# Two token tiles and the first value weights loaded from a second DMA queue, in an eight-core transformer block

## The chip, the cores and the metric

The kernel runs on all eight cores of one Trainium2 chip, without any exchange between them. A core has five engines with an instruction stream each: TensorE (PE) multiplies matrices, VectorE (DVE), ScalarE (ACT) and GpSimd (POOL) work on tiles, and SyncE (SP) in this kernel only issues DMAs. The metric is the device time of one execution on the slowest core, in microseconds (us).

## The reference

The computation is one block of attention and a gated feed-forward layer in float32, with layer norms around both:

```
x = x + layernorm(attention(layernorm(x), W_Q, W_K, W_V, W_O))
x = x + layernorm(ffn(layernorm(x), w1, w3, w2))
```

Here x is 2 x 1024 x 512, attention is causal with 16 heads of 128, and the feed-forward layer has 1365 hidden columns with weights cut to three values (`ternary_quant`). The part that matters below is the first layer norm of x and the first three projections: `q`, `k` and `v` are `einsum` products of the normed x with the weights of a head.

## The kernel before

Four cores share one of the two batches. Each core loads all 1024 tokens of its batch, as eight tiles `xin[:, n, :]` of 128 tokens x 512 floats (256 KB each), and computes keys and values for all of them and queries for its own 256 tokens. Every float32 operand is split into a rounded high part and a low part (`x_hi`, `x_lo`, `first_v_hi`, `first_v_lo` and so on), so that a product takes three matmuls. After this beginning the kernel loops over 16 heads and then runs the feed-forward layer.

The order of the work is written out by hand for each engine, in one function per engine. An engine takes its instructions strictly in that order, and waits on semaphores that the others raise. The beginning goes like this, for token tile n:

- SP issues `load_x(n)` (L449), which lands 256 KB in `xin[:, n, :]` and raises `s_xin[n]`. In between it issues `load_first_v` (L483: the first values' weights, two halves of 256 KB, tile `raw_v`) and `load_first_kq` (L465: the first key and query weights, tile `raw_kqo`).
- DVE computes `x_statistics` (L778 and L781), POOL the reciprocal root of the variance (L553 and L556), and DVE norms the tile (`early_norm`, L785; ACT does it for tiles 4 and 5, L640).
- PE transposes the normed tile (`x_transpose`, L1068), ACT takes the high part (`x_hi`, L645) and DVE the low part (`x_lo`, L800).
- PE multiplies values (L1115) for tiles 0 to 3, and then the first keys (L1085), which need tiles 0 to 7 in part.

VectorE's own order at the beginning matters most for what follows:

```
x_statistics(0, 2)
x_statistics(2, 1)
early_norm(0)
early_norm(1)
x_statistics(3, 1)
x_lo(0)
x_lo(1)
early_norm(2)
early_norm(3)
first_v_lo(0)
first_v_lo(1)
```

`x_statistics(0, 2)` waits for tiles 0 and 1, runs both L778, then both L781. PE has 13 and then 5 matmuls of an identity matrix (`keep_busy`, L1054) at the very beginning, ahead of and between the first transposes. ACT begins with a load of its function table.

Of the kernel before, what the change touches and what calls it, by code (L numbers as in the profile page):

```python
# [22 lines left out]
P = 128  # L23
# [11 lines left out]
HK = KT // QT  # L35
# [151 lines left out]
def block_kernel(nc, x, xq, mask_in, wkqo, wv, w1, w3, w2, out):  # L187
    ctx = ExitStack()
    with ctx:
        def sem(name):  # L190
            return ctx.enter_context(nc.semaphore(name))
# [11 lines left out]
        def part(tensor, taken, *shape):  # L203

            n = 1
            for s in shape:
                n *= s
            names = "abcd"[:len(shape)]
            sizes = {names[i]: shape[i] for i in range(1, len(shape))}
            taken[0] += n  # L210
            return tensor[:, taken[0] - n:taken[0]].rearrange(f"p ({' '.join(names)}) -> p {' '.join(names)}", **sizes)
# [17 lines left out]
        xin = part(tern_f32, [0], KT, D)  # L229
# [22 lines left out]
        def sbuf(name, *shape):  # L252
            whole = (slice(None),) * (1 + len(shape))
            return ctx.enter_context(nc.sbuf_tensor(name, [P, *shape], F32))[whole]

        raw_kqo, raw_v = sbuf("raw_kqo", 3 * D), sbuf("raw_v", C * 2 * E)
# [34 lines left out]
        s_xin = [sem(f"s_xin{n}") for n in range(KT)]  # L291
# [12 lines left out]
        s_v0_in = [sem(f"s_v0_in{n}") for n in range(2)]  # L304
# [39 lines left out]
        def full(op):  # L344

            return USE[op] + 1
# [5 lines left out]
        def half_of(k):  # L352
            return slice(k * HALF, (k + 1) * HALF)
# [30 lines left out]
        def raw_kq(n):  # L384

            return probs[:, 0:2 * D] if n == 1 else raw_kqo[:, 0:2 * D]

        def v_half(half):

            return slice(half * C // 2 * 2 * E, (half + 1) * C // 2 * 2 * E)  # L390
# [50 lines left out]
        def g_bank(i):  # L441
            cols = up_cols(i)
            return tp[i % 2][:, 0:cols.stop - cols.start].rearrange("p (m q) -> p m q", q=P)

        @block.sync
        def _(sp):
            def load_x(n):
                tile = HK - 1 - n if n < HK else n
                sp.dma_start(xin[:, n, :], x[tile * P:(tile + 1) * P, :]).then_inc(s_xin[n], 16)  # L449

            def block_rows(g):

                return slice((HK - 1 - g) * OWN, (HK - g) * OWN), slice(g * OWN, (g + 1) * OWN)

            def load_kq(n):

                if n == 2:
                    sp.wait_ge(s_k0, 1)
                    sp.wait_ge(s_kq, 1)
                elif n > 2:  # L460
                    sp.wait_ge(s_kq, n)
                sp.dma_start(raw_kq(n), wkqo[n, :, 0:2 * D]).then_inc(s_kq1_in if n == 1 else s_kq_in, 16)

            def load_first_kq(half):
                sp.dma_start(raw_kqo[:, half_of(half)], wkqo[0, :, half_of(half)]).then_inc(s_kq0_in[half], 16)  # L465

            def load_o(n):

                if n > 1:
                    sp.wait_ge(s_o, n - 1)  # L470
                sp.dma_start(raw_kqo[:, 2 * D:3 * D], wkqo[n, :, 2 * D:3 * D]).then_inc(s_o_in, 16)

            def load_v(pair):

                if pair == 1:
                    for half in s_v0:
                        sp.wait_ge(half, 1)
                elif pair:
                    sp.wait_ge(s_v, pair - 1)
                sp.dma_start(raw_v, wv[pair]).then_inc(s_v_in, 16)  # L480

            def load_first_v(half):
                sp.dma_start(raw_v[:, v_half(half)], wv[0, :, v_half(half)]).then_inc(s_v0_in[half], 16)  # L483

            for n in range(4):
                load_x(n)
            for half in range(2):
                load_first_v(half)
            for n in range(4, 6):
                load_x(n)  # L490
            load_first_kq(0)
            for n in range(6, KT):
                load_x(n)
            load_first_kq(1)
            sp.dma_start(mask[:, :], mask_in).then_inc(s_mask, 16)
            load_kq(1)
            load_v(1)
            load_o(1)

            sp.wait_ge(s_blank, HK)  # L500
            for g in range(HK):
                sp.dma_start(mask_low[g * OWN:(g + 1) * OWN, g * P:(g + 1) * P], mask_in[0:OWN, 0:P]
                             ).then_inc(s_mask_low, 16)

            sp.dma_start(raw_tern[:, MC:MC + W3_FIRST, :], w3[:, 0:W3_FIRST, :]).then_inc(s_w_in[1], 16)
            load_kq(2)
            sp.dma_start(raw_tern[:, MC + W3_FIRST:2 * MC, :], w3[:, W3_FIRST:MC, :]).then_inc(s_w_in[1], 16)
            load_v(2)
            for h in range(HEADS - 1):
                load_o(h + 2)  # L510
                if h + 3 < HEADS:
                    load_kq(h + 3)
                if h == 0:
                    sp.wait_ge(s_rows, HK)
                    sp.dma_start(raw_tern[:, 0:MC, :], w2).then_inc(s_w_in[2], 16)
                if h == 3:
                    sp.wait_ge(s_abs, 2 * MC)
                    sp.dma_start(raw_tern[:, 0:MC, :], w1).then_inc(s_w_in[0], 16)
                if h % 2 and (h + 5) // 2 < PAIRS:
                    load_v((h + 5) // 2)  # L520
                if h == HEADS - 3:

                    sp.wait_ge(s_v, PAIRS - 1)
                    for g in range(HK):
                        rows, here = block_rows(g)
                        sp.dma_start(x_res[here, 0, :], xq[rows, :]).then_inc(s_res, 16)
                    sp.dma_start(x_res[:, 1, :], xq[P:ROWS, :]).then_inc(s_res, 16)

            sp.wait_ge(s_acc, full(("Q", LAST, 0)))
            for n, pieces in enumerate((slice(0, UPS * 2), slice(UPS * 2, MC))):  # L530
                sp.dma_start(raw_w2t[:, pieces, :], w2[:, pieces, :]).then_inc(s_w2_again[n], 16)
            sp.wait_ge(s_fin, 1)
            for g in range(HK):
                rows, here = block_rows(g)
                sp.dma_start(out[rows, :], fin[here, 0, :]).then_inc(s_out, 16)
            sp.wait_ge(s_fin, 2)
            sp.dma_start(out[P:ROWS, :], fin[:, 1, :]).then_inc(s_out, 16)
            sp.wait_ge(s_out, 16 * (1 + HK))
# [95 lines left out]

        @block.scalar
        def _(act):
            def x_norm(n):

                act.wait_ge(s_xshift, SCALAR_NORMS.index(n) + 1)
                nc.scalar.activation(xin[:, n, :], xin[:, n, :], ACT.Identity, bias=x_shift[:, n:n + 1],  # L640
                                     scale=x_rstd[:, n:n + 1]).then_inc(s_xn, 1)
# [21 lines left out]
            def result_hi(op):  # L663
                act.wait_ge(s_acc, full(op))
                hi, _, src = result_places(op)
                nc.scalar.activation(hi, src, ACT.Copy, scale=SCALE if op[0] == "Q" else 1.0).then_inc(s_acc_hi, 1)  # L666
# [20 lines left out]
            x_hi(2)  # L687
            x_hi(3)
            x_norm(4)
            x_norm(5)  # L690
            first_kq_hi(0)
            x_hi(4)
# [12 lines left out]
            for h in range(HEADS):  # L705
                for op in scalar_steps(h):
# [10 lines left out]
                    elif op[0] == "T":  # L717
                        n = 3 * h + op[2]
                        act.wait_ge(s_t, n + 1)
                        nc.scalar.activation(t_places(h, op[2])[0], t_bank(op[2]), ACT.Copy).then_inc(s_t_hi, 1)  # L720
                    elif is_z(op):

                        act.wait_ge(s_acc, full(op))
                        nc.scalar.activation(zt[:, op[1] % 2, 0, z_cols(op)], z_bank(op)[:, 0, z_cols(op)], ACT.Copy
                                             ).then_inc(s_z_hi, 1)
                    elif op[0] == "Y":
                        act.wait_ge(s_y, C * op[1] + op[2] + 1)
                        hi, _, main, _ = y_places(op)
                        nc.scalar.activation(hi, main, ACT.Copy).then_inc(s_y_hi, 1)  # L729
                    elif op[0] == "X":  # L730
                        x1_hi(0)
                    elif op[0] == "kq":
                        kq_hi(op[1])
                    elif op[0] == "o":
                        o_hi(op[1])
                    elif op[0] == "v":
                        v_hi(op[1])
                    elif op[0] == "nat":
                        rows_hi(op[2])
                    else:  # L740
                        result_hi(op)
# [694 lines left out]
```

## Time and profile before

| what | us |
|---|---|
| median of 3 timed runs (lowest to highest) | 359.74 (359.37 to 360.33) |
| the profiled execution, slowest core | 359.8 |
| its span, core 6, first to last instruction | 357.9 |
| spans of the eight cores | 356.8 to 357.9 |
| PE busy of the span | 347.4 (97%) |
| DVE, ACT, POOL busy | 263.3, 158.2, 93.6 |

The span is what the trace covers; 1.9 us of the profiled execution lie outside it. PE is busy for 97% of the span, so nearly all that can be gained or lost by a change of loads lies in the few microseconds in which PE is not yet working on the block.

### The profile page before, as it was taken

How to read it: one execution, taken by the hardware profiler on the slowest of the kernel's cores; microseconds unless marked ns; L12 is line 12 of the kernel's file. 1: busy time of each engine (PE TensorE's matmuls, PEld its weight loads, DVE VectorE, ACT ScalarE, POOL GpSimd, SP SyncE). 2: the span in 40 equal slices, each digit the busy share in tenths (PEclk: the TensorE clock that was granted, in tenths of full speed). 3: DMA queues.
4: the chain of work that ended last, by engine and by line, in shares of the span. 5: the costliest groups of instructions: out<-in, count | busy, mean ns of one | idle time of the engine just before them, and what ended most of it. 6: DMA issues, size and time to landing. Idle time of an engine off the chain costs nothing.

```text
span 357.9 us, 5533 instructions; the slowest of 8 cores (356.8 to 357.9 us)
## 1 busy us (share of the span) xinstructions
PE 347.4 (97%) x2126; PEld 309.1 (86%) x2126; DVE 263.3 (74%) x563; ACT 158.2 (44%) x333; POOL 93.6 (26%) x83
## 2 busy tenths in 40 slices
PE   6899999999999999999999999999999999999993
PEld 6888989898989898889988998889898989978882
DVE  4974495879774766856697779776977758878983
ACT  1484672446236533644363635363437245333320
POOL 3362841241224032304222403240243101211000
PEclk9999999999999999999999999999999999999998
DMA  6997385120394120212022201211031200920001
GB/s 172 330 275 200 92 264 148 59 76 14 90 302 113 57 88 7 82 60 89 2 68 79 55 34 60 88 31 59 1 90 38 52 0 13 280 65 0 0 2 59
DMA packets 9098, 32.14 MB, mean 90 GB/s; under 512 B 1136, under 2 KB 1264, under 8 KB 8304
## 3 DMA queue, kind: packets, MB, share of 16 engines
q1 hardware_dynamic: 9072, 31.79, 29.8%
q8 instruction: 17, 0.28, 0.3%
q14 instruction: 9, 0.07, 0.1%
HBM read 31.26 MB, written 0.52 MB: 89 GB/s over the span
## 4 chain that ended last, share of the span: by engine, by line
PE 92%; DVE 3%; DMA 2%; POOL 1%; issue 1%; ACT 0%; SPq 0%; POOLq 0%; DVEq 0%
PE score L1085 12%; PE accum L1085 12%; PE accum L1115 12%; PE score L1137 9%; PE accum L1097 6%; PE tp L1202 6%; PE score L1340 4%; PE tp L1155 4%; PE accum L1250 3%; PE tp L1250 3%; PE accum L1366 3%; PE tp L1204 3%; PE accum L1177 2%; PE score L1177 2%; DMA ternary_f<-x 2%; PE accum L1228 2%
## 5 line engine op out<-in xcount | busy, mean ns | idle before, releaser
L577 POOL TENSOR_TENSOR w_kqo<-raw_kqo,w_kqo 128x512 fp32r<-128x512 f32 x16 | 20.7, 1295 | 129.7 <-ACT w_kqo L654 129.7
L714 ACT ACTIVATE probs<-score,small 128x512 f32<-128x512 f32 x48 | 32.8, 686 | 48.3 <-DVE small L914 33.1
L1115 PE MATMUL accum<-w_v,tokens 128*128 128x256 f32 x384 | 50.7, 286 | 0.0
L1085 PE MATMUL score<-tokens,w_kqo 128*128 128x512 f32 x192 | 47.9, 398 | 0.0
L1115 PEld LDWEIGHTS accum<-w_v,tokens 128*128 128x128 f32 x384 | 47.3, 191 | 0.2 <-issue 0.2
L1085 PE MATMUL accum<-tokens,w_kqo 128*128 128x512 f32 x192 | 46.4, 390 | 0.0
L1085 PEld LDWEIGHTS accum<-tokens,w_kqo 128*128 128x128 f32 x192 | 36.0, 188 | 7.7 <-DVE w_kqo L795 0.2
L1085 PEld LDWEIGHTS score<-tokens,w_kqo 128*128 128x128 f32 x192 | 34.9, 188 | 6.7
L567 POOL TENSOR_TENSOR w_kqo<-raw_kqo,w_kqo 128x1024 fp32r<-128x1024 f32 x14 | 33.6, 2400 | 13.9 <-ACT w_kqo L650 13.9
L1137 PE MATMUL score<-keys,qt 128*128 128x512 f32 x144 | 35.8, 391 | 0.1
L587 POOL TENSOR_TENSOR w_v<-raw_v,w_v 128x1024 fp32r<-128x1024 f32 x7 | 16.8, 2406 | 61.3 <-ACT w_v L661 61.3
L1202 PE MATMUL tp<-by_rows 128*128 128x512 f32 (+1 forms) x116 | 31.8, 339 | 0.0
L1137 PEld LDWEIGHTS score<-keys,qt 128*128 128x128 f32 x144 | 26.5, 188 | 5.6 <-DVE keys L810 0.5
L1097 PE MATMUL accum<-tokens,w_kqo 128*128 128x256 f32 x192 | 26.7, 288 | 0.0
L1204 PE MATMUL tp<-by_rows 128*128 128x256 f32 (+1 forms) x116 | 26.7, 249 | 0.0
L810 DVE TENSOR_TENSOR keys<-score,keys 128x512 fp32r<-128x512 f32 x16 | 11.1, 692 | 20.6 <-ACT keys L666 20.6
L932 DVE TENSOR_TENSOR by_rows<-tp,by_rows 128x512 fp32r<-128x512 f32 x32 | 22.0, 688 | 5.2 <-ACT by_rows L720 5.2
L1097 PEld LDWEIGHTS accum<-tokens,w_kqo 128*128 128x128 f32 x192 | 23.8, 189 | 0.4 <-issue 0.4
L810 DVE TENSOR_TENSOR values<-accum,values 128x512 fp32r<-128x512 f32 x16 | 11.0, 690 | 17.3 <-ACT values L666 17.3
L729 ACT ACTIVATE y_rows<-tp 128x256 fp32r<-128x256 f32 x29 | 11.2, 385 | 27.8 <-PE tp L1204 27.8
L1202 PEld LDWEIGHTS tp<-by_rows 128*128 128x128 f32 x116 | 21.8, 188 | 1.5
L666 ACT ACTIVATE values<-accum 128x512 fp32r<-128x512 f32 x16 | 9.5, 602 | 29.9 <-PE accum L1115 29.9
(165 smaller groups left out, 719.0 us busy)
## 6 DMA issues: line engine op xcount, KB each, us to landing
raw_kqo<-wkqo SPq DMA_DIRECT2D x14, 512.0 KB, 3.6
ternary_f<-w SPq DMA_DIRECT2D x2, 2816.0 KB, 11.5
raw_kqo<-wkqo SPq DMA_DIRECT2D x18, 256.0 KB, 2.7
raw_v<-wv SPq DMA_DIRECT2D x7, 512.0 KB, 3.6
ternary_f<-x SPq DMA_DIRECT2D x8, 256.0 KB, 7.1
ternary_f<-w SPq DMA_DIRECT2D x1, 1536.0 KB, 11.2
tokens_f<-w SPq DMA_DIRECT2D x1, 1536.0 KB, 8.7
ternary_f<-w SPq DMA_DIRECT2D x1, 1280.0 KB, 8.3
```

What stands on the lines that cost most here:

```text
L567: nc.gpsimd.tensor_tensor(w_kqo[:, n % 2, 1, 0:2 * D], raw_kq(n), f32(w_kqo[:, n % 2, 0, 0:2 * D]), ALU.subtract).then_inc(s_kq, 1)
L577: nc.gpsimd.tensor_tensor(w_kqo[:, n % 2, 1, 2 * D:3 * D], raw_kqo[:, 2 * D:3 * D], f32(w_kqo[:, n % 2, 0, 2 * D:3 * D]), ALU.subtract).th ...
L714: nc.scalar.activation(probs[:, PLACES[n]:PLACES[n] + HALF], score[n][:, :], ACT.Exp, bias=negmax[:, t:t + 1], scale=1.0 if n == 1 else -1 ...
L810: nc.vector.tensor_tensor(lo, src, f32(hi), ALU.subtract).then_inc(s_acc_free, 1)
L932: nc.vector.tensor_tensor(lo, t_bank(op[2]), f32(hi), ALU.subtract).then_inc(s_t_free, 1)
L1085: ins = nc.tensor.matmul(bank(op)[:, :], w_kqo[:, head % 2, a, c * E:(c + 1) * E], xnt[:, b, c, half_of(half)], start=(c == 0 and n == 0), ...
L1097: ins = nc.tensor.matmul(dst, w_kqo[:, head % 2, a, D + c * E:D + (c + 1) * E], own[:, b, c, :, 0:OWN], start=(c == 0 and n == 0), stop=(c ...
L1115: ins = nc.tensor.matmul(bank(op)[:, k * 2 * E:(k + 1) * 2 * E], xnt[:, a, c, q_tile(2 * part + k)], w_v[:, pair % 2, b, c * 2 * E:(c + 1) ...
L1137: ins = nc.tensor.matmul(score[tile + half][:, :], qt[:, a, q_tile(tile)], kt[:, b, half_of(half)], start=(n == 0), stop=(n == 2))
L1202: nc.tensor.matmul(sums[:, :, first:P], x_rows[:, 0, j, q_tile(c)], p[:, :, q], start=(j == 0), stop=False)
L1204: ins = nc.tensor.matmul(sums[:, 0:2, first:P], x_rows[:, 1, j, q_tile(c)], p[:, 0:2, q], start=False, stop=(j == HK - 1))
L1250: ins = nc.tensor.matmul(bank(op)[:, :], zt[:, h % 2, a, z_tile(t)], w_kqo[:, (h + 1) % 2, b, 2 * D:3 * D], start=(n == 0), stop=(n == 2))
```

## The change

The loads of token tiles 2 and 3 and of the two halves of the first values' weights are issued by ScalarE, at the top of its program. SyncE issues the others in their old order, without these four. The bytes, the destinations and the semaphores stay as they are.

```
-            for n in range(4):
-                load_x(n)
-            for half in range(2):
-                load_first_v(half)
-            for n in range(4, 6):
-                load_x(n)
+
+            for n in (0, 1, 4, 5):
+                load_x(sp, n)
             load_first_kq(0)
             for n in range(6, KT):
-                load_x(n)
+                load_x(sp, n)
...
         @block.scalar
         def _(act):
+            def load_first_v(half):
+                act.dma_start(raw_v[:, v_half(half)], wv[0, :, v_half(half)]).then_inc(s_v0_in[half], 16)
+
+            for n in range(2, 4):
+                load_x(act, n)
+            for half in range(2):
+                load_first_v(half)
```

SyncE's rows at the beginning of its program before: each row is a line, an operation, what it writes and reads, and how often. Tiles of x stand as ternary_f<-x.

```order
L445 UNCONDITIONAL_BRANCH
L449 DMA ternary_f<-x 128x512 x4
L483 DMA raw_v<-wv 128x512 x2
L449 DMA ternary_f<-x 128x512 x2
L465 DMA raw_kqo<-wkqo 128x512
L449 DMA ternary_f<-x 128x512 x2
L465 DMA raw_kqo<-wkqo 128x512
```

And SyncE's in the changed kernel, where the same function stands on other lines:

```order
L449 UNCONDITIONAL_BRANCH
L447 DMA ternary_f<-x 128x512 x4
L465 DMA raw_kqo<-wkqo 128x512
L447 DMA ternary_f<-x 128x512 x2
L465 DMA raw_kqo<-wkqo 128x512
```

The first row of four holds tiles 0, 1, 4 and 5 now, where it held 0 to 3; the two loads of raw_v are gone from this engine, and what stood behind them moves up.

ScalarE's rows at the beginning of its program before:

```order
L635 UNCONDITIONAL_BRANCH
L645 ACT_TABLE_LOAD
L645 ACTIVATE tokens<-tp 128x4x128 x2
L676 ACTIVATE w_v<-raw_v 128x512 x2
L645 ACTIVATE tokens<-score 128x4x128 x2
```

And ScalarE's in the changed kernel:

```order
L629 UNCONDITIONAL_BRANCH
L447 DMA ternary_f<-x 128x512 x2
L632 DMA raw_v<-wv 128x512 x2
L647 ACT_TABLE_LOAD
L647 ACTIVATE tokens<-tp 128x4x128 x2
L678 ACTIVATE w_v<-raw_v 128x512 x2
```

The four DMAs stand ahead of the table load and of all that ACT computes; behind them nothing has moved. DVE, PE and POOL have the same rows as before.

## Rows read from the trace of the kernel before

**Rows 1.** Spans and granted clock of cores 0, 6 and 7

```profile
core 0: 356.8 us, clock 0.997
...
core 6: 357.9 us, clock 0.996
core 7: 357.8 us, clock 0.994
```

**Rows 2.** Chain of waits, core 6, its beginning: start us, us, what

```profile
1.66 5.65 DMA ternary_f<-x
...
21.25 3.00 PE accum L1085 x12
```

**Rows 3.** Chain of waits, core 4, its beginning

```profile
2.13 6.48 DMA ternary_f<-x
...
20.62 2.96 PE accum L1085 x12
```

**Rows 4.** Chain of waits, core 7, its beginning

```profile
21.30 3.00 PE accum L1085 x12
```

**Rows 5.** Chain of waits, core 0, its beginning

```profile
20.30 2.96 PE accum L1085 x12
```

**Rows 6.** DMA issues, core 6, of 0.7 to 1.15 us: x count, size, us to landing

```profile
ternary_f<-x SPq DMA_DIRECT2D x1, 256.0 KB, 2.8
```

**Rows 7.** DMA issues, core 6, of 1.15 to 1.6 us

```profile
ternary_f<-x SPq DMA_DIRECT2D x1, 256.0 KB, 3.0
```

**Rows 8.** DMA issues, core 6, of 4.0 to 4.4 us

```profile
ternary_f<-x SPq DMA_DIRECT2D x1, 256.0 KB, 7.8
```

**Rows 9.** DMA rate of core 6, 0 to 10 us, in 40 slices of 0.25 us

```profile
GB/s 0 0 0 0 0 0 0 106 25 180 393 393 377 418 352 344 385 156 0 0 0 0 0 82 213 270 262 328 328 221 139 197 229 246 262 303 328 328 377 287
```

**Rows 10.** DMA rate of core 7, 0 to 10 us, in the same slices

```profile
GB/s 0 0 0 0 0 0 0 49 57 115 311 361 303 361 361 377 336 90 0 0 0 0 8 246 311 344 410 385 369 369 328 279 213 311 238 131 336 410 418 385
```

**Rows 11.** DMA rate of core 6, 302 to 312 us, in slices of 0.25 us

```profile
GB/s 0 0 0 0 0 0 57 123 197 287 524 647 0 147 295 492 344 442 246 295 49 0 0 98 246 344 197 393 246 344 197 295 393 336 221 295 287 287 410 369
```

**Rows 12.** Timeline, core 6: start us, us, engine, line, operation, [idle before]

```profile
0.72 1.28 ACT L645 ACT_TABLE_LOAD   x1 [0.72 <-PEq L1425]
...
0.73 1.83 SPq L449 DMA_DIRECT2D ternary_f<-x  x4
...
1.55 5.84 PE L1054 MATMUL accum<-identity 128*128 128x128 f32 x26 [1.55 <-POOL identity L546]
...
7.33 0.69 DVE L778 BATCH_NORM_STATS2 small<-ternary_f 128x6 f32<-128x512 f32 x1 [2.24 <-DMA ternary_f<-x]
...
8.73 1.11 PE L1068 MATMUL tp<-identity,ternary_f 128*128 128x128 f32 x8 [1.34 <-DVE ternary_f L785]
...
9.43 1.08 ACT L645 ACTIVATE tokens<-tp 128x512 fp32r<-128x512 f32 x2 [7.42 <-PE tp L1068]
...
10.40 1.15 ACT L676 ACTIVATE w_v<-raw_v 128x512 fp32r<-128x512 f32 x2
```

**Rows 13.** Timeline, core 4, 4 to 10 us

```profile
4.21 1.29 DVE L778 BATCH_NORM_STATS2 small<-ternary_f 128x6 f32<-128x512 f32 x2 [1.68 <-DMA ternary_f<-x]
...
7.20 0.66 PE L1068 MATMUL tp<-identity,ternary_f 128*128 128x128 f32 x4 [0.55 <-DVE ternary_f L785]
...
8.63 0.69 DVE L778 BATCH_NORM_STATS2 small<-ternary_f 128x6 f32<-128x512 f32 x1 [0.47 <-DMA ternary_f<-x]
```

**Rows 14.** Timeline of DVE, core 0, 3 to 9 us

```profile
4.95 0.69 DVE L778 BATCH_NORM_STATS2 small<-ternary_f 128x6 f32<-128x512 f32 x1 [0.39 <-DMA ternary_f<-x]
```

**Rows 15.** Core 7 by stretches: us, busy of each engine, PEclk, DMA share, GB/s

```profile
8.60:12.00 3.40, 3.40 (x19) 3.37 (x18) 2.88 (x7) 2.23 (x4) 1.34 (x3) 0.50 0.95 296
```

**Rows 16.** Timeline of PE, core 7, 4 to 12.2 us

```profile
8.33 1.73 PE L1068 MATMUL tp<-identity,ternary_f 128*128 128x128 f32 x8 [1.88 <-DVE ternary_f L785]
```

**Rows 17.** Timeline of DVE, core 7, 0 to 14 us

```profile
6.93 0.69 DVE L778 BATCH_NORM_STATS2 small<-ternary_f 128x6 f32<-128x512 f32 x1 [1.43 <-DMA ternary_f<-x]
```

More of the change, by code:

```diff
@@ L443, in g_bank, with load_x @@
             return tp[i % 2][:, 0:cols.stop - cols.start].rearrange("p (m q) -> p m q", q=P)
+        def load_x(engine, n):
+            tile = HK - 1 - n if n < HK else n
+            engine.dma_start(xin[:, n, :], x[tile * P:(tile + 1) * P, :]).then_inc(s_xin[n], 16)
         @block.sync
         def _(sp):
-            def load_x(n):
-                tile = HK - 1 - n if n < HK else n
-                sp.dma_start(xin[:, n, :], x[tile * P:(tile + 1) * P, :]).then_inc(s_xin[n], 16)
             def block_rows(g):
@@ L480, in load_v @@
                 sp.dma_start(raw_v, wv[pair]).then_inc(s_v_in, 16)
-            def load_first_v(half):
-                sp.dma_start(raw_v[:, v_half(half)], wv[0, :, v_half(half)]).then_inc(s_v0_in[half], 16)
-            for n in range(4):
-                load_x(n)
-            for half in range(2):
-                load_first_v(half)
-            for n in range(4, 6):
-                load_x(n)
+            for n in (0, 1, 4, 5):
+                load_x(sp, n)
             load_first_kq(0)
             for n in range(6, KT):
-                load_x(n)
+                load_x(sp, n)
             load_first_kq(1)
```

## The prediction, made before the changed kernel ran

> **What bounds the kernel now.** I read the page first: PE is busy for 97% of the span, so a change of loads can only count where PE has nothing to do, at the beginning. There the chain of waits is the view to read. On core 6, the slowest, it begins with the DMA of token tile 2, issued at 1.66 us, and DVE starts on that tile's statistics at 7.33 us, after an idle wait of 2.24 us [rows 2, 12]. From there it runs without a gap through DVE, POOL and PE to the first keys' matmuls at 21.25 us; I call this moment the key start. Does a microsecond there count in the end? Compare the cores: key starts at 20.30 (core 0), 21.25 (core 6) and 21.30 us (core 7) go with spans of 356.8, 357.9 and 357.8 us [rows 1, 2, 4, 5]. Span less key start is 336.5, 336.65 and 336.5: what is lost ahead of the key start is lost for good, one to one. So the whole question is where the change puts the key start of the slowest core.
>
> Two things about the loads are to be seen. First, tiles 0 and 1 land early, 2.8 and 3.0 us after their issues at 0.73 and 1.19 us, so at 3.5 and 4.2 us [rows 6, 7, 12]. Second, the DMA rate of core 6 is at 340 to 420 GB/s from 2.5 to 4.25 us, falls to zero from 4.5 to 5.75 us, and then comes back lower [rows 9]. Core 7 has the same pause from 4.5 to 5.5 us [rows 10]. By 4.5 us some 0.8 MB have moved, which is three tiles. Tile 2 is the one that the pause catches on core 6 (its last part lands at 1.66 + 5.65 = 7.31 us), on core 4 it is tile 3, which lands at 2.13 + 6.48 = 8.61 us [rows 2, 3]. SP had issued more loads by then, so the pause isn't a lack of requests. It isn't bound to the first loads either: when two large loads of other weights start at 303 us, the rate is zero from 305.25 to 305.75 us again, some 3.5 us in [rows 11]. I take it as a pause of the memory side that comes soon after a burst begins, whichever queue asks.
>
> **What the change does, part by part.**
>
> The issues. Four DMAs take 1.83 us on SP [rows 12]; on ACT they stand ahead of its table load of 1.28 us, which now starts at 0.72. Both together end at 0.72 + 1.83 + 1.28 = 3.83 us, and ACT's first work waits for PE until 9.43 us: cost 0, with 5.6 us of cover. On SP, tiles 4 and 5 and what follows are issued up to 1.9 us earlier; they are not awaited on the chain.
>
> Tiles 2 and 3. Both are asked for as early as tiles 0 and 1 now, so the wait of 2.24 us for tile 2 goes. What is late next? DVE takes its program in order: statistics of tile 0, then of tile 1, then of tile 2. So tile 1 is next. What tile 1's landing means for the key start is read on core 4, where tile 2 came in time. There the two statistics ran from 4.21 to 5.50 us, the second one for 0.69, so tile 1 was taken at 4.81 us; DVE then waited only 0.47 us for tile 3, and the key start was 20.62 us [rows 3, 13]. Without this wait it would have been 20.15 us: tile 1 plus 15.34 us. (The steps between are POOL's two roots, one after the other, and the norms.) With tile 2 and 3 early, the key start is tile 1's landing plus 15.34 us.
>
> Tile 1's landing. This is the term that decides. Before, tile 1 was second in a queue that had the 16 DMA engines for itself. Now tiles 0 and 2 start together, and tiles 1 and 3 behind them, so tile 1 comes in between the third and the fourth place of the same bytes. The rate of rows 9 is that of busy engines already, 393 GB/s or 0.67 us for a tile, so that I give the second queue no added rate. The trace shows no second queue at work. The bounds are therefore wide: below, tile 1 lands where it does now, at most 4.95 us (core 0) [rows 14]; above, in fourth place as the latest tile 3 does now, 8.61 us. I take the third place with the pause, 7.31 us, because by the pause's start three tiles' bytes have moved in all, and two queues share them: tiles 0 and 2 are then in, tile 1 only in part. It is a wait on tile 1 of the same size as the one on tile 2 that is removed, but ahead of more work.
>
> The Trainium skill, "DMA: Bandwidth & Descriptors", section "Issuing engines are not separate DMA queues", says the same against the change: DMAs begun by ScalarE, SyncE or GpSimd run on the same 16 engines and interleave, and a second issuer only saves issue time. By that rule tile 1 is delayed by tiles 2 and 3; were it wrong, and each queue had its own rate, tile 1 would land as before, which is the third case below. No run so far shows which.
>
> The clock. On core 7 the first transposes began after PE had been idle for 1.88 us, and the granted clock was 0.50 of full speed from 8.6 to 12.0 us, that is 1.2 GHz of 2.4; on core 6 the idle time was 1.34 us, and the transposes took 1.11 us where core 7's took 1.73 [rows 12, 15, 16]. From tile 2's statistics to the key start core 7 took 21.30 - 6.93 = 14.37 us, core 6 21.25 - 7.33 = 13.92 us [rows 2, 4, 12, 17]: the low clock costs 0.45 us. With tile 1 at 7.31 us the first transposes begin 2.39 us later, as on core 4 (7.20 - 4.81) [rows 13], at 9.70 us. The warm-up matmuls end at 1.55 + 5.84 = 7.39 us, so PE sits idle for 2.3 us, more than on core 7. I count the 0.45 us in full; its bounds are 0 and 0.45.
>
> The value weights. On ACT they come behind tiles 2 and 3 and share with tiles 4 and 5, so the second half moves from sixth to about eighth place. The eighth load, tile 5, lands at 4.02 + 7.8 = 11.8 us now [rows 8], and ACT took up the halves at 10.40 and about 10.98 us [rows 12]. In the predicted case all of this is 1.85 us later, so the cover is enough (12.8 against 11.8 us). If the key start comes earlier than now, the cover is gone and up to some 0.5 us of the gain with it.
>
> **The sum.** Key start 7.31 + 15.34 + 0.45 = 23.10 us, against 21.25 now: +1.85 us. The profiled execution took 359.8 us (span 357.9 and 1.9 around it), 0.06 above the median of the runs; so 359.74 + 1.85 = 361.6 us.
>
> **The rivals.**
>
> No pause on tile 1 (not slower). If the pause belongs to the one queue's third and fourth load, two queues with two tiles each may pass before it comes. Four tiles at 0.67 us each, from tile 0's landing at 3.5 us, put tile 1 at 5.5 us. Key start 20.84 us: -0.41 us, 359.3 us. For it speaks that SP's issues were ahead of the rate by then and only tiles 2 and 3 were caught; against it the second pause at 305 us, inside one large load. It decides as soon as tile 1 is in by 5.9 us on all cores.
>
> SP's queue keeps its rate (not slower). If ACT's loads start later than SP's or get less of the engines, tile 1 lands by 4.95 us as now. Key start 20.29 us: -0.96 us, 358.8 us. Even this is only 0.27%. Against it: ACT is free at 0.72 us, as early as SP at 0.73 [rows 12], so its loads won't be late.
>
> Fourth place with the pause (slower). Tile 1 lands at 8.61 us on some core, and the slowest of eight counts: 8.61 + 15.34 + 0.45 = 24.40 us, +3.15 us, 362.9 us. For it speaks that the last of a tile's parts came late on one core or another.
>
> **How the numbers follow.** A measurement of this kernel can tell about 0.3%, or 1.1 us, from no change. Tile 1 caught by the pause: 0.55, of which 0.40 is the forecast and 0.15 the fourth place; its own range is 361.2 (third place, full clock: +1.40) to 362.9 us, and I leave 0.05 of it for milder pauses that end within 0.3%. No pause: 0.32. SP keeps its rate: 0.10. Something unseen: 0.03. Faster by over 0.3% needs the third case and a little more: 0.07. Within 0.3%: 0.05 + 0.32 + 0.06 = 0.43. Slower: 0.50. Cases of both signs hold the chance, so the range spans them: 359.0 to 362.7 us leaves out the end of each.
>
> **What would show it.** In the changed kernel's chain of waits the first link on the slowest core is the DMA of tile 1, not of tile 2 or 3. DVE's statistics of tile 0, 1 and 2 show the wait ahead of the second or first, and none ahead of the third. The DMA rate falls to nothing near 4.5 us as before. The key start is tile 1's landing plus 15.3 to 15.8 us, and span less key start is still about 336.5 us. PE's first transposes start near 9.7 us, some cores at half clock. I am wrong if tile 1 lands before 6 us on all cores, if there is no pause, or if another wait (the value weights' second half) takes its place.

## The result, and the profile after

The changed kernel is slower. Its time over that of the kernel before, both on one chip, is 1.0086, with a 95% interval of 1.0067 to 1.0105; on 359.7 us that is +3.1 us (2.4 to 3.8), where +1.85 was predicted. Three of its eight executions were undisturbed, at 362.55, 362.57 and 363.49 us, and the ratio rests on these. A second measurement (experiment 10) gave 1.0085 (1.0070 to 1.0101). The direction was forecast, and so was the wait that tells it, the one on tile 1; the size was not, since one term of the sum came out too small.

The profiled execution took 363.49 us. The page's busy times, and the two queues that issue loads (packets, MB, share of the engines' span):

```profile
PE 347.9 (96%) x2126; PEld 309.4 (86%) x2126; DVE 262.2 (73%) x563; ACT 158.3 (44%) x333; POOL 93.5 (26%) x83
...
q1 hardware_dynamic: 8496, 30.74, 26.5%
q10 hardware_dynamic: 576, 1.05, 0.9%
```

q10 is ACT's queue: 1.05 MB is its four loads of 256 KB. PE's work is within 0.5 us of what it was, so the time was lost in waiting. Spans and granted clock by core:

```profile
core 4: 358.2 us, clock 0.997
core 5: 360.8 us, clock 0.990
core 6: 358.9 us, clock 0.994
core 7: 361.5 us, clock 0.989
```

The cores lay within 1.1 us of each other before; now they are 3.3 us apart. The chain of waits of core 7, the slowest (start us, us, what):

```profile
1.18 8.43 DMA ternary_f<-x
...
9.63 0.69 DVE small L780
...
10.50 0.25 POOL small L547
...
11.42 0.56 DVE ternary_f L787
...
12.02 2.14 PE tp L1070 x8
...
25.40 1.83 PE accum L1087 x7
```

It begins with SP's second load, issued at 1.18 us, which is tile 1. That tile landed at 9.61 us; before, the first link was tile 2, landed at 7.31 [rows 2]. The key start went from 21.25 to 25.40 us. The chain of core 4, the fastest:

```profile
1.18 5.56 DMA ternary_f<-x
...
6.77 0.69 DVE small L780
...
22.07 2.96 PE accum L1087 x12
```

The same link, 2.87 us shorter, and the key start 3.33 us earlier. DVE's timeline on core 7, with the idle time before an instruction in brackets:

```profile
6.66 0.69 DVE L780 BATCH_NORM_STATS2 small<-ternary_f 128x6 f32<-128x512 f32 x1 [4.13 <-DMA ternary_f<-x]
9.63 0.69 DVE L780 BATCH_NORM_STATS2 small<-ternary_f 128x6 f32<-128x512 f32 x1 [2.28 <-DMA ternary_f<-x]
...
10.46 0.66 DVE L780 BATCH_NORM_STATS2 small<-ternary_f 128x6 f32<-128x512 f32 x1
```

Three statistics in a row, for tiles 0, 1 and 2. The wait of 2.24 us ahead of the third one [rows 12] is gone; it stands ahead of the second now, with 2.28 us, and the first one is late too. On core 4 tile 0's row is this one:

```profile
4.62 0.69 DVE L780 BATCH_NORM_STATS2 small<-ternary_f 128x6 f32<-128x512 f32 x1 [2.09 <-DMA ternary_f<-x]
```

Next, the loads of core 7 in the first 10 us: GB/s in slices of 0.25 us, and what each queue moved (packets, MB, share):

```profile
GB/s 0 0 0 0 0 0 0 0 123 123 172 188 229 246 319 352 230 254 287 156 98 0 8 172 393 328 238 287 393 328 369 369 336 279 303 295 238 336 369 361
...
q1 hardware_dynamic: 552, 1.02, 40.9%
q10 hardware_dynamic: 554, 1.02, 31.8%
```

And the rate of core 4:

```profile
GB/s 0 0 0 0 0 0 0 123 8 221 205 213 410 426 393 410 377 385 279 123 16 180 295 410 401 344 336 279 262 344 328 295 229 205 246 147 123 180 172 229
```

The two queues moved 1.02 MB each: they share the engines half and half. So tiles land in pairs: on core 7 tiles 0 and 2 at 6.63 and 6.44 us, tiles 1 and 3 at 9.61 and 9.42. Both rates fall to nearly nothing, core 7's at 5.25 us and core 4's at 5.0, for some 0.5 us (before: 1.25 us, from 4.5 [rows 9]). Core 2 has no such fall; its lowest rate in these microseconds is 180 GB/s:

```profile
GB/s 0 0 0 0 0 0 16 115 0 66 115 172 287 418 393 410 393 393 393 418 361 262 180 336 369 360 303 238 254 197 303 262 270 270 229 262 246 189 213 221
```

Up to 4.5 us core 7 gets 123 to 352 GB/s and core 4 up to 426. In this execution the cores part by their numbers: over cores 0 to 7 tile 1 is taken up at 7.27, 8.28, 6.62, 8.20, 6.77, 8.75, 7.04 and 9.63 us, later on every odd core. (The experiments below show that it isn't always the odd ones.)

The clock in two stretches of core 7 (us, busy time of PE, PEld, DVE, ACT and POOL, then PEclk, the DMA share and GB/s):

```profile
8.60:12.00 3.40, 0.00 (x0) 0.00 (x0) 2.21 (x6) 0.00 (x0) 1.33 (x4) 0.50 1.02 310
12.00:16.00 4.00, 3.85 (x18) 3.37 (x18) 3.20 (x7) 2.23 (x4) 2.11 (x5) 0.59 0.89 307
```

And on core 4:

```profile
8.60:12.00 3.40, 2.43 (x18) 2.00 (x18) 2.90 (x6) 1.74 (x4) 2.56 (x6) 1.00 0.93 262
```

PE's timeline on core 7 shows that the engine had been idle for 5.65 us when the clock was low; on core 4, the only one of the eight that kept it, it had been idle for 3.01 us, and the clock was still full:

```profile
12.02 2.13 PE L1070 MATMUL tp<-identity,ternary_f 128*128 128x128 f32 x8 [5.65 <-DVE ternary_f L787]
```

Last, ACT's timeline on core 7, with its four loads (ACTq) ahead of the table load:

```profile
0.72 0.86 ACTq L447 DMA_DIRECT2D ternary_f<-x  x2
1.62 1.05 ACTq L632 DMA_DIRECT2D raw_v<-wv  x2
2.69 1.28 ACT L647 ACT_TABLE_LOAD   x1 [2.69 <-issue]
...
14.68 1.14 ACT L678 ACTIVATE w_v<-raw_v 128x512 fp32r<-128x512 f32 x2
```

The table load ends at 3.97 us; ACT's first work comes at 9.80 us at the earliest (core 2). The values' weights are taken up at 14.68 us with no wait for them.

### The profile page after: what moved, and what is told of

It is laid out like the page before. It is cut to its first block, busy times and chain, and to the rows that moved or that the text cites. A ratio compares the mean times of both kernels' runs of the same rounds, so it can differ in the third digit from the quotient of the medians.

```text
span 361.5 us, 5533 instructions; the slowest of 8 cores (358.2 to 361.5 us)
## 1 busy us (share of the span) xinstructions
PE 347.9 (96%) x2126; PEld 309.4 (86%) x2126; DVE 262.2 (73%) x563; ACT 158.3 (44%) x333; POOL 93.5 (26%) x83
## 3 DMA queue, kind: packets, MB, share of 16 engines
q10 hardware_dynamic: 576, 1.05, 0.9%
## 4 chain that ended last, share of the span: by engine, by line
PE 92%; DVE 2%; DMA 2%; POOL 1%; issue 1%; ACT 0%; POOLq 0%; SPq 0%; DVEq 0%
PE score L1087 12%; PE accum L1087 12%; PE accum L1117 11%; PE score L1139 9%; PE accum L1099 6%; PE tp L1204 6%; PE score L1342 4%; PE tp L1157 4%; PE accum L1252 3%; PE tp L1252 3%; PE accum L1368 3%; PE tp L1206 3%; DMA ternary_f<-x 2%; PE accum L1179 2%; PE score L1179 2%; PE accum L1230 2%
## 5 line engine op out<-in xcount | busy, mean ns | idle before, releaser
L722 ACT ACTIVATE by_rows<-tp 128x512 fp32r<-128x512 f32 x32 | 19.1, 599 | 8.2 <-PE tp L1157 7.3
```

## The experiments

My theory after the result: a load comes in by its place among all loads that both queues have issued, and tile 1 had gone from second to a shared third and fourth place. Rivals: a second queue is dear in itself (it halves something, or is slow to start), or the value weights, not the tiles, do the harm. The time before differs from chip to chip (359.6 to 363.6 us), so each ratio is to the kernel before on the same chip.

**1. One queue, tile 1 fourth.** The kernel before with another order of loads, and no second queue.

```
-            for n in range(4):
+            for n in (2, 0, 3, 1):
                 load_x(n)
```

> All loads on SyncE's queue alone, but in the order in which the two queues brought the tiles: 2, 0, 3, 1, then the value weights. Theory (place: tile 1 is late because it comes in fourth place among the bytes, and the second queue itself costs nothing): tile 1 lands at 7.6 to 8.6 us as tile 3 did before, the latest key start is 23.0 to 24.4 us, ratio 1.006 to 1.009. Rival (two queues at once are dear in themselves: the engines lose rate or the pause comes earlier): one queue brings tile 1 by 7.3 us, key start at most 22.7 us, ratio at most 1.004.

Measured: 1.0077 (1.0061 to 1.0092). The chain of core 1, the slowest:

```profile
2.12 6.12 DMA ternary_f<-x
...
8.26 0.69 DVE small L778
...
10.65 2.13 PE tp L1068 x8
```

Tile 1, fourth in the queue, lands at 8.24 us and finds the transposes at half clock (2.13 us). The loss is about the change's, without a second queue (the intervals overlap; the kernel before took 361.6 us on this chip and 359.6 us in the change's measurement, so only the ratios compare). Averaged over the eight cores tile 1 is taken up at 7.71 us here and at 7.82 in the change, so the place is enough for the mean. It isn't for the spread: the cores lie between 6.92 and 8.26 us here, between 6.62 and 9.63 there.

**2. Two queues, tiles 0 and 1 first.** As the change, but tile 1 goes with tile 3 on ACT.

```
+            for n in (0, 2, 4, 5):
+                load_x(sp, n)
...
+            for n in (1, 3):
+                load_x(act, n)
```

> Two queues as in the change, but tiles 0 and 2 on SyncE and tiles 1 and 3 on ScalarE, so that tiles 0 and 1 share the engines first, then 2 and 3. Theory (place): tile 1 lands with tile 0, at 4.6 to 6.6 us, tiles 2 and 3 together at 6.6 to 9.6 us; the key start is the latest of tile 1 + 15.3, tile 2 + 13.9 and tile 3 + 12.0, so 20.5 to 23.5 us, ratio 1.000 to 1.006. Rival (two queues dear in themselves): as slow as the change, 1.008 or more.

Measured: 1.0037 (1.0023 to 1.0051), less than half of the change's loss. Core 1, DVE's timeline:

```profile
6.60 1.29 DVE L780 BATCH_NORM_STATS2 small<-ternary_f 128x6 f32<-128x512 f32 x2 [4.07 <-DMA ternary_f<-x]
```

The wait ahead of tile 1 is gone: both statistics run in one piece. What remains is that the pair lands at 6.57 us here, while it lands at 4.26 us on the best core (4). Two loads at once finish together, some 0.2 us apart, and on cores 1, 2, 5 and 7 late. The place doesn't explain this rest: with one queue, in the trace of the kernel before, tile 1 was taken up by 4.95 us on every core [rows 14].

**3. Only the tiles on ACT**, with the value weights left on SP behind tiles 0 and 1.

```
+            for n in (0, 1):
+                load_x(sp, n)
             for half in range(2):
+                load_first_v(sp, half)
+            for n in (4, 5):
+                load_x(sp, n)
...
+            for n in range(2, 4):
+                load_x(act, n)
```

> Only tiles 2 and 3 on ScalarE's queue, the value weights on SyncE's behind tiles 0 and 1. Theory (place): nothing changes for tile 1, it shares with tiles 2 and 3 all the same and lands at 6.6 to 9.6 us, ratio 1.007 to 1.010. Rival (the value weights' halves, moved ahead of tiles 4 and 5 on the second queue, are what delays the chain): ratio at most 1.003.

Measured: 1.0065 (1.0050 to 1.0080). The chain of core 2, the slowest:

```profile
1.17 6.34 DMA ternary_f<-x
...
23.60 1.61 PE accum L1089 x6
```

Most of the loss is there without the value weights; the interval overlaps the change's.

**4. Only the value weights on ACT**, with all the tiles in order on SP.

```
+            for n in range(6):
+                load_x(sp, n)
...
+            for half in range(2):
+                load_first_v(act, half)
```

> Only the two halves of the value weights on ScalarE's queue, the tiles 0 to 7 in order on SyncE's. Theory (place: whatever the second queue asks for at the start takes half of the rate): tile 0 shares with the first half and tile 1 with the second, tile 1 lands at 6.6 to 9.6 us, tiles 2 and 3 behind it, ratio 1.006 to 1.010. Rival (the two queues matter only in that tiles 2 and 3 overtake): tile 1 by 5 us and tile 2 as before, ratio 0.998 to 1.002.

Measured: 1.0075 (1.0058 to 1.0092). The chain of core 1, the slowest:

```profile
1.65 7.93 DMA ternary_f<-x
```

And DVE's taking up of tile 1 on that core:

```profile
8.50 0.69 DVE L778 BATCH_NORM_STATS2 small<-ternary_f 128x6 f32<-128x512 f32 x1 [1.69 <-DMA ternary_f<-x]
```

Tile 1 is late as in the change, and tile 2, SP's third load and the first link, lands at 9.58 us. The halves of the value weights are asked for at 0.72 and 1.17 us here and take the places that tiles 2 and 3 have in the change. So 3 and 4 don't add up to the change: whatever stands at the head of the second queue, token tile or not, costs about the same. This is what the rule of places asks for, and it rules out that the value weights alone do the harm. The other rival, a second queue that is dear in itself, would give 3 and 4 too; against it stand 1, which loses about as much without a second queue, and 2 and 6, which use both queues and lose 0.37 and 0.22%.

**5. ACT waits for tile 1** before it issues its four loads.

```
+            act.wait_ge(s_xin[1], 16)
             for n in range(2, 4):
                 load_x(act, n)
```

> The changed kernel, but ScalarE issues its four loads only when tile 1 has landed; SyncE goes on with tiles 4, 5 and the rest as in the change. Theory (place): tiles 0 and 1 have the engines almost for themselves again and land as before, by 5 us (tile 1 before tile 4 in one queue); tiles 2 and 3 are asked for at some 4.5 us, behind tiles 4 and 5, and land after 8 us; key start = tile 2 + 13.9, 22 us or later, ratio 1.003 to 1.010. What tells it apart is tile 1: by the theory it is back at 4 to 5 us, by the rival (a second queue's use in itself makes the loads slow) it isn't.

Measured: 1.0162 (1.0111 to 1.0212), worse than expected. The chain of core 0:

```profile
1.19 3.41 DMA ternary_f<-x
...
4.62 0.39 ACTq L447
...
5.04 10.29 DMA ternary_f<-x
...
15.35 0.70 DVE small L781
```

Tile 1 is back at 4.60 us, as wanted. But ACT's loads, issued at 4.62 and 5.04 us, took up to 10.29 us. What the queues moved from 7 to 9 us, in which only q1, SP's queue, has a row:

```profile
q1 hardware_dynamic: 329, 0.59, 90.7%
```

From 9 to 11 us:

```profile
q1 hardware_dynamic: 214, 0.39, 78.7%
q10 hardware_dynamic: 81, 0.16, 21.0%
```

And the issues of 4.5 to 6.6 us (the last column is the median time to landing):

```profile
ternary_f<-x ACTq DMA_DIRECT2D x2, 256.0 KB, 9.1
...
mask<-mask_in SPq DMA_DIRECT2D x1, 256.0 KB, 8.1
```

SP's load of the mask, issued at 4.50 us, landed at 12.60; ACT's tile 2, issued 0.12 us later, at 12.44. From its issue up to 9.49 us no packet of ACT's queue moved, and over the eight cores the first one came at 8.3 to 9.5 us, when SP's queue had moved 1.58 to 1.98 MB, six to seven and a half loads of the seven to nine that it had issued ahead. The two queues didn't share half and half here: the bytes came in the order in which both had issued. What my expectation left out is how much SP had issued by 4.6 us.

**6. Both wait.** As 5, and SP issues tiles 4 to 7 and the rest only when tile 2 is in.

```
+            for n in (0, 1):
+                load_x(sp, n)
+            sp.wait_ge(s_xin[2], 16)
+            for n in (4, 5):
+                load_x(sp, n)
```

> As the run in which ScalarE waits for tile 1, but SyncE too holds back tiles 4, 5 and all behind them, until tile 2 has landed, so that nothing stands ahead of ScalarE's loads when they are issued. Theory (place in the common order of issue of both queues: in the run before, tile 2 was issued behind eight loads of SyncE and came after them): tile 2 lands 2.8 to 3.5 us after its issue, by 8.2 us, tile 3 less than 1 us behind it; key start 21 to 22.5 us, ratio 0.999 to 1.005. Rival (ScalarE's queue is served late or slowly in itself): tile 2 lands after 10 us, key start after 24 us, ratio above 1.008.

Measured: 1.0022 (1.0010 to 1.0034). On core 6 ACT's first load, tile 2, of the issues from 4.2 to 4.5 us:

```profile
ternary_f<-x ACTq DMA_DIRECT2D x1, 256.0 KB, 3.0
```

With nothing issued ahead of it, the load takes 3.0 us, what SP's take [rows 7]; ACT's queue isn't slow. The rest of the loss is on the chain of the same core:

```profile
4.72 5.63 DMA ternary_f<-x
...
10.38 0.70 DVE small L784
```

Tile 3, ACT's second load, is late at 10.35 us, 3.0 us behind tile 2 where I expected less than 1, and the key start of this core is 23.34 us, beyond the 22.5 that I expected. The core's rate from 0 to 10 us:

```profile
GB/s 0 0 0 0 0 0 0 0 123 115 352 385 352 385 320 66 0 0 0 0 0 0 0 98 344 426 336 361 205 41 90 106 123 197 180 66 90 115 328 270
```

It is 41 to 197 GB/s from 7.25 to 9.5 us: a slump comes again, some 1.5 us after the new burst's first bytes at 5.75 us. On cores 3, 4 and 7 the chain's last load is a half of the value weights, which waits here behind the tiles.

**7. A long warm-up.** The change, with more matmuls of the identity, so that PE has work until the transposes. The two numbers count pairs: 13 stands for the 26 matmuls that the rows of before show [rows 12].

```
-WARM_UP, BETWEEN = 13, 5
+WARM_UP, BETWEEN = 28, 5
```

> The changed kernel with 28 identity matmul pairs ahead of the first transposes, not 13, so that TensorE is not idle ahead of them. Theory (low clock): the granted clock stays at 1.0 up to the key start on the slowest core, key start less tile 1 falls from 15.7 to 16.0 back to 15.3 us, ratio 1.006 to 1.009, about 0.4 us under the change. Rival (the 0.4 us have another cause): key start less tile 1 stays at 15.7 or more.

Measured: 1.0064 (1.0040 to 1.0088). PE's timeline on core 3, the slowest:

```profile
1.55 8.25 PE L1056 MATMUL accum<-identity 128*128 128x128 f32 x56 [1.55 <-POOL identity L540]
10.70 0.66 PE L1070 MATMUL tp<-identity,ternary_f 128*128 128x128 f32 x4 [0.90 <-DVE ternary_f L787]
```

The same core's window of 8 to 12 us, in the columns above:

```profile
8.00:12.00 4.00, 2.75 (x24) 2.32 (x23) 3.11 (x8) 0.60 (x1) 2.57 (x6) 1.00 0.86 233
```

The clock stays full, and from taking up tile 1 (8.31 us) to the key start (23.61) it is 15.30 us, where core 7 of the change needs 25.40 - 9.63 = 15.77 at half clock. So the clock's term is shown in the trace, at 0.47 us. The times can't tell it: the two intervals overlap. The longer warm-up has a price too: on cores 1, 2 and 4, whose tile 1 was taken up by 7.01 us, the chain holds no load, and the warm-up matmuls themselves hold up the transposes.

**8. Norms ahead of tile 2's statistics.** The kernel before, one queue, with another order on DVE: the wait for tile 2 no longer holds up the norms of tiles 0 and 1.

```
             x_statistics(0, 2)
-            x_statistics(2, 1)
             early_norm(0)
             early_norm(1)
+            x_statistics(2, 1)
             x_statistics(3, 1)
```

> The kernel before with one edit: VectorE norms tiles 0 and 1 ahead of the statistics of tile 2, so that its wait for tile 2 is filled with work. Theory (what the wait on tile 2 costs is an order of VectorE's, not a lack of a queue): the first transposes start about 1.5 us earlier, the key start by 0.4 to 1.0 us earlier, ratio 0.997 to 0.999. If the wait for tile 2 had other work behind it that is bound later anyway (value weights, POOL's roots): 1.000.

Measured: 0.9981 (0.9965 to 0.9997). DVE's timeline on core 0:

```profile
7.19 0.55 DVE L785 TENSOR_SCALAR ternary_f<-ternary_f,small 128x512 f32<-128x512 f32 x1 [0.46 <-POOL small L556]
7.66 0.69 DVE L778 BATCH_NORM_STATS2 small<-ternary_f 128x6 f32<-128x512 f32 x1
```

Tile 2's statistics have no wait ahead of them, on any core. The norms fill the time in which the tile is on its way. That the key start comes 0.4 to 1.0 us earlier, as expected, isn't shown: it lies at 20.29 to 21.10 us over the cores, against 20.30 to 21.30 in the kernel before.

**9. And the low parts too**: x_lo(0) goes ahead of x_statistics(3, 1) as well.

```
             early_norm(1)
+            x_statistics(2, 1)
+            x_lo(0)
             x_statistics(3, 1)
-            x_lo(0)
             x_lo(1)
```

> As the one before, and the low part of tile 0 ahead of the statistics of tile 3, which fills that wait too. Theory: key start 0.7 to 1.3 us earlier than before, ratio 0.996 to 0.998. Rival: 1.000 as above.

Measured: 1.0013 (0.9989 to 1.0037): not the further gain that I expected, and not to be told from no change. Its key starts, 20.6 to 21.1 us, are no earlier than those of 8; POOL's roots stand in the chain by then, and no later load.

**10 and 11. The change again, and 8 again**, on one chip with 6.

> The changed kernel again, on the same chip as the others of this set. All theories: tile 1 lands at 6.5 to 9.6 us, ratio 1.006 to 1.010; it is the yardstick for the two others.

> The kernel before with VectorE's norms of tiles 0 and 1 ahead of the statistics of tile 2, again, with more rounds. Theory (the wait on tile 2 is an order of VectorE's): ratio 0.997 to 0.999 with the interval under 1. Rival: 1.000.

Measured: 1.0085 (1.0070 to 1.0101) for the change, and 0.9986 (0.9975 to 0.9996) for the norms first. The latter is a version faster than both kernels, 0.14 to 0.19% under the kernel before, and it loads by one queue. The gain is small: both intervals end just under 1, and the repeat's key starts, 20.17 to 21.94 us, don't show where it comes from.

## Why the prediction was right in direction and short in size

**What is lost ahead of the key start is lost one to one.** Right but for 0.4 us. Span less key start is 336.1 to 336.2 us on all eight cores, against 336.5 predicted. The piece that became shorter is the last one: VectorE's last instruction on core 7 ends 4.07 us later than before, but from the issue of the last store to the end of the span it is 2.42 to 2.44 us over the cores, against 2.75 to 2.98 before. Why the end is shorter stays open.

**The wait on tile 2 goes, tile 1 is next late.** Right: the first link of the chain is tile 1 on the slowest core, and DVE's wait stands ahead of the second statistics.

**Key start is tile 1 plus 15.3 to 15.8 us.** Right on the core that counts. Core 4, at full clock, took 22.07 - 6.77 = 15.30 us; core 7, at half clock, 25.40 - 9.63 = 15.77. Cores 1 and 5 took more, 16.04 and 15.95: there the second group of warm-up matmuls, 2.13 us at half clock, stands in the chain itself. The full 0.45 us of clock that I took was due on core 7, and experiment 7 gave it back. On core 4 the clock was full after 3.01 us of idle PE, so a wait ahead of the transposes doesn't lower it on every core.

**Tile 1's landing, "third place with the pause, 7.31 us".** This is the step that failed. It landed at 9.61 us on the core that counts, 1.0 us beyond my upper bound of 8.61. Two things were off. First, the place: I let tile 1 come in between the third and the fourth, but with equal shares tiles 1 and 3 land 0.2 us apart, so that tile 1 lands with the last of the four. Fourth place was the rival to which I gave 0.15. Second, the spread: 7.31 and 8.61 us were the latest landings of eight cores under one queue, and under two the cores lie further apart. Tile 1 is taken up at 6.62 to 9.63 us here and at 6.36 to 8.70 in the second measurement, against 6.92 to 8.26 in the same place by one queue (experiment 1), and the slowest core sets the time. With 9.61 us my own sum gives 9.61 + 15.34 + 0.45 = 25.40, which is the key start that core 7 shows. Its +4.15 us less 0.55 that came back behind it (336.65 to 336.1) is the +3.6 of this execution's span.

That the time still fell at the end of my range, 362.8 us by the ratio against 359.0 to 362.7, I owe to the fourth place's 362.9, which set that end, and not to the forecast of 361.6. (The 361.2 us that I gave for the third place at full clock should be 361.1: 359.74 + 1.40.)

**No added rate from the second queue.** Right: 1.02 MB of each in 10 us on core 7. The eight cores moved 2.09 MB on average in these 10 us, as much as with one queue in experiment 1 (2.10) and little more than before (1.96); no slice is above 426 GB/s, which the kernel before reaches too. I had drawn on the Trainium skill, "DMA: Bandwidth & Descriptors", section "Issuing engines are not separate DMA queues", by which a second issuer shares the same 16 engines and interleaves. The changed kernel's pairs agree. In experiment 5 the queues did not interleave from 4.62 to 9.49 us; from 7 to 9 us SP's queue had 90.7% of the engines' time and ACT's no row. There the measurement decides.

**The pause.** It came on the slowest core, later and shorter (0.5 us), and a slump came in experiment 6's second burst. But the delay of tile 1 doesn't hang on it, as I had thought: core 2 had no pause, and its tile 1 still landed at 6.60 us, 1.1 us later than the 5.5 that I gave to the case without one. In rows 11 I also read the times wrongly: the two empty slices in a row stand at 307.25 to 307.75 us and a single one at 305.0, none at 305.25 to 305.75. That the pause belongs to the memory side was argued only; nothing here was tried on its cause.

**Issues on ACT and value weights cost nothing.** Right in the changed kernel, where tile 1 covers them. Experiment 4 shows that the value weights are not harmless: alone at the head of ACT's queue they cost what the tiles cost.

**The rivals on the other side.** "No pause on tile 1" and "SP's queue keeps its rate" both needed tile 1 in by 5.9 us; no core had it before 6.60, or 6.34 in the second measurement.

## What to carry to other kernels

Here a second queue added no rate to a first one that already kept the engines busy (2.09 and 2.10 MB in 10 us); it changed the order in which bytes came, and the tile that the chain needs first then shared with those needed later. Before moving a load, write down what each awaited tile's place becomes, count a tile that shares as landing when its partner does, and take the slowest core's rate. A wait for a late tile may be cheaper to fill with work that is ready than to shorten: experiment 8 gained 0.14 to 0.19%, the second queue lost 0.86%.

## What the runs showed of the hardware

Both queues' loads came in by a common order of issue: 3.0 us for a load with nothing ahead of it, 7.8 us for the same load when seven of SP's loads were still on their way, the mask as the last of them issued 0.12 us ahead (experiments 6 and 5), and equal shares where both issue side by side (1.02 MB each). Which part keeps that order no row shows.

Two queues from the start set neighbouring cores apart. In the change's trace tile 0 lands at 4.6 to 4.9 us on even cores and at 6.1 to 6.6 on odd ones; its second measurement gave 4.2 to 4.6 and 5.7 to 6.9. In experiments 2, 3, 4 and 7, on two other chips than that second measurement, it is in some pairs the even core that is late: in 3 tile 0 is taken up at 5.49 and 4.37 us on cores 0 and 1, and at 5.47 and 4.33 on cores 2 and 3. In all these six runs the two cores of each pair (0 and 1, 2 and 3, 4 and 5, 6 and 7) are 0.45 to 2.70 us apart; in the runs with one queue at the start it is 0.02 to 1.05 us. What the cores of a pair share, and which of them comes first, stays open; loading the same tile on fewer cores, which could tell, was not tried.
